# First stage of a two-layer cross-attention kernel: max units, row maxima and first scores of step 0 placed one chunk pair earlier

### Which function is being tuned?

```python
q = shape(layernorm(x) @ wq, T)          # T = 256, 16 heads of 16
k = shape(ctx @ wk, S)                   # S = 4096
v = shape(ctx @ wv, S)
scores = einsum('bhtd,bhsd->bhts', q, k) + bias       # relative-position bias
weights = softmax(scores, axis=-1)
x = x + transpose(einsum('bhts,bhsd->bhtd', weights, v)) @ wo
# then: selective scan, channel mix, masked cross-attention over the same
# context, time mix, quantised gated MLP, each added to x
```

### What does the change do?

The units of step 0 run beside pairs 3 to 6 instead of 4 to 7. `at_dve_top` stands ahead of VectorE's part of chunk (7,0), `at_pe_rows` after the second key half of that chunk, `at_act_rows` after ScalarE's part of it, and the first two scores and their bias inside chunk (7,1). Step 0's rows go to PSUM bank 3. The query load of group 0 goes ahead of the store of chunk (2,1) in the sync engine's queue, where it stood behind it. GpSimd's writes of ones to `Kz` move one pair earlier. Two copies in `at_dve_top`, in every step, become reductions over an axis of length 1. Seven units of step 1 stay after pair 7.

```diff
         def rows_bank(L, k):
-            return UBANK[(rows_before(L, k) + k) % 3]
+            return UBANK[(rows_before(L, k) + k) % 3] if L or k else 3
...
-            e.tensor_copy(mparts[:, 0, :], mneg[:, :]).then_inc(sem("at_top"), 1)
+            e.tensor_reduce(mparts[:, 0, :], mneg[:, :].unsqueeze(2), AX.X, ALU.max).then_inc(sem("at_top"), 1)
...
-            e.tensor_copy(mparts[:, 1, :], mres[:, :]).then_inc(sem("at_top"), 1)
+            e.tensor_reduce(mparts[:, 1, :], mres[:, :].unsqueeze(2), AX.X, ALU.max).then_inc(sem("at_top"), 1)
...
         def early_units(do, e, i, s, cuts):
-                    u = UNITS // 4 * (i - 4) + 8 * s + k
+                    u = UNITS // 4 * (i - 3) + 8 * s + k
...
# at_pe, at_dve, at_act: the top, rows, first scores and bias of step 0 only for L == 1
...
# sync engine
+                if i == 2:
+                    q_load(sp, 0, 0)
                 kv_store(sp, 0, i, 1)
...
-                if i == 2:
-                    q_load(sp, 0, 0)
...
# GpSimd: at_pool_ones with pairs 3 to 6, after the wait for q_stored
...
# ScalarE
                     kv_act(act, i, s)
+                    if (i, s) == (7, 0):
+                        at_act_rows(act, 0, 0)
...
# VectorE
-            for i in range(4, 8):
+            for i in range(3, 7):
                 for s in range(2):
                     kv_dve(dve, 0, i, s, early_units(at_dve_unit, dve, i, s, (0, 2, 5, 6, 8)))
+            at_dve_top(dve, 0, 0)
+            kv_dve(dve, 0, 7, 0)
+            kv_dve(dve, 0, 7, 1, lambda place: at_dve_bias(dve, 0, place - 1) if 1 <= place <= 2 else None)
...
# TensorE
-            for i in range(4, 8):
+            for i in range(3, 7):
                 for s in range(2):
                     kv_pe(pe, 0, i, s, early_units(at_pe_unit, pe, i, s, (0, 2, 4, 6, 8)))
+            kv_pe(pe, 0, 7, 0, lambda place: at_pe_rows(pe, 0, 0) if place == 2 else None)
+            pe.wait_ge(sem("at_ones"), B * HG)
+            kv_pe(pe, 0, 7, 1, lambda place: at_pe_scores(pe, 0, 0, place) if place < 2 else None)
```

More of the change, by code:

```diff
@@ L578, in at_pe_rows @@
             e.wait_ge(sem("at_mparts"), at_count(L, k, 1, 1))
-            e.wait_ge(sem("at_seen"), at_count(L, 0, UNITS, rows_before(L, k) + 1))
+            e.wait_ge(sem("at_seen"), at_count(L, 0, UNITS, rows_before(L, k) + 1) if L or k else UNITS + 3)
             for hh in range(HG):
@@ L805, in at_pe @@
                     at_pe_unit(e, L, 0, u)
[L806 to L814, removed]
+                for u in range(DONE[L]):
+                    at_pe_unit(e, L, 1, u)
+                at_pe_rows(e, L, 0)
+                e.wait_ge(sem("at_ones"), B * HG * (L + 1))
+                for u in range(DONE[L], DONE[L] + 2):
+                    at_pe_unit(e, L, 1, u)
+                for i in range(2):
+                    at_pe_scores(e, L, 0, i)
+            for u in range((DONE[L] + 2) * L, LEAD[L]):
                 at_pe_unit(e, L, 1, u)
@@ L822, in at_dve @@
                     at_dve_unit(e, L, 0, u)
[L823 to L829, removed]
+                at_dve_top(e, L, 0)
+            for u in range(LEAD[L]):
                 at_dve_unit(e, L, 1, u)
@@ L861, in at_act @@
                 table_of(e, ACT.Exp)
-            at_act_rows(e, L, 0)
+                at_act_rows(e, L, 0)
             for k in range(STEPS):
@@ L1750, in _ @@
             kv_pool(pool, 0, 0, 1)
-            with pool.Fori(1, 4) as i:
+            with pool.Fori(1, 3) as i:
                 for s in range(2):
@@ L1758, in _ @@
                     pool.wait_ge(sem("kv_lo1"), 2 * i + s + 2)
-                    at_pool_ones(pool, s, i - 4)
-                    pool.wait_ge(sem("at_ones"), 2 * (i - 4) + s + 1)
+                    at_pool_ones(pool, s, i - 3)
+                    pool.wait_ge(sem("at_ones"), 2 * (i - 3) + s + 1)
+            for s in range(2):
+                kv_pool(pool, 0, 7, s)
             mask_pool(pool)
@@ L1837, in _ @@
             dve.tensor_scalar(acoef[:, :], acoef[:, :], -1.0, None, ALU.mult).then_inc(sem("c_dve"), 1)
-            with dve.Fori(2, 4) as i:
-                for s in range(2):
-                    kv_dve(dve, 0, i, s)
-            for i in range(4, 8):
+            for s in range(2):
+                kv_dve(dve, 0, 2, s)
+            for i in range(3, 7):
                 for s in range(2):
                     kv_dve(dve, 0, i, s, early_units(at_dve_unit, dve, i, s, (0, 2, 5, 6, 8)))
+            at_dve_top(dve, 0, 0)
+            kv_dve(dve, 0, 7, 0)
+            kv_dve(dve, 0, 7, 1, lambda place: at_dve_bias(dve, 0, place - 1) if 1 <= place <= 2 else None)
             dve.wait_ge(sem("kv_vcopied"), 4 * NCH + 2)
@@ L1889, in _ @@
             kv_pe(pe, 0, 1, 1)
[L1890 to L1893, removed]
+            for s in range(2):
+                kv_pe(pe, 0, 2, s)
+            for i in range(3, 7):
                 for s in range(2):
                     kv_pe(pe, 0, i, s, early_units(at_pe_unit, pe, i, s, (0, 2, 4, 6, 8)))
+            kv_pe(pe, 0, 7, 0, lambda place: at_pe_rows(pe, 0, 0) if place == 2 else None)
+            pe.wait_ge(sem("at_ones"), B * HG)
+            kv_pe(pe, 0, 7, 1, lambda place: at_pe_scores(pe, 0, 0, place) if place < 2 else None)
             pe.wait_ge(sem("at_zero"), 1)
```

### What does the profiler show before the change?

The page is one execution under the profiler, slowest core; times in us unless marked ns, Lnnn a source line. Parts: engine busy times, 40 slices in busy tenths (PEclk is TensorE's granted clock), DMA queues, the critical chain, the costliest instruction groups (busy, mean ns, idle before and its releaser), DMA issues.

```text
span 1310.8 us, 25420 instructions
## 1 busy us (share of the span) xinstructions
PE 1223.3 (93%) x8927; PEld 632.4 (48%) x8927; DVE 1035.8 (79%) x2258; ACT 853.9 (65%) x1142; POOL 648.1 (49%) x364
## 2 busy tenths in 40 slices
PE   7989799999999999979999869999999999998887
PEld 4656444454454456435666521344444444445543
DVE  3347899999999982269999659788888888875676
ACT  3444367667767766456777264589889889895513
POOL 2236513322390040029999136477777777775600
PEclk9999899999999999999999975699999999998998
DMA  6887696576655501106666778145345354400000
GB/s 203 288 262 236 180 205 149 135 174 170 139 127 111 99 6 67 41 0 194 209 200 199 187 197 166 19 81 99 77 88 95 71 99 86 80 1 25 1 1 17
DMA packets 98926, 156.82 MB, mean 120 GB/s; under 512 B 9552, under 2 KB 56400, under 8 KB 98304
## 3 DMA queue, kind: packets, MB, share of 16 engines
q1 hardware_dynamic: 95600, 147.65, 45.5%
q10 hardware_dynamic: 3216, 7.71, 2.0%
HBM read 112.37 MB, written 42.95 MB: 118 GB/s over the span
## 4 chain that ended last, share of the span: by engine, by line
PE 71%; DVE 9%; issue 7%; ACT 5%; DMA 3%; POOL 2%; SPq 2%; ACTq 0%; POOLq 0%; DVEq 0%
PE PS L623 17%; PE PS L573 16%; PE PS L604 16%; PE PS L322 6%; PE PS L313 5%; DMA v_ones<-Pz 2%; ACT Pz L745 2%; PE PS L1033 2%; DVE Pz L666 2%; PE PS L597 1%; PE PS L452 1%; ACT Pz L743 1%; SPq L300 1%; PE PS L894 1%; DVE Kz L1152 1%
## 5 line engine op out<-in xcount | busy, mean ns | idle before, releaser
L745 ACT ACTIVATE Pz<-PS 128x1024 f32<-128x1024 f32 x488 | 475.7, 1021 | 162.4 <-PE PS L604 156.8
L573 PE MATMUL PS<-Kz,Qz 96*128 96x512 bf16 x1024 | 370.8, 402 | 21.0 <-DMA Qz<-q_parts 10.4
L666 DVE CUSTOM_DVE_ANT_0 Pz<-PS,Tz 128x512 bf16<-128x512 f32 x512 | 334.2, 689 | 50.4 <-PE PS L573 49.0
L763 POOL TENSOR_TENSOR Pz<-Pz 128x1024 int32<-128x1024 int32 x128 | 303.1, 2369 | 130.1 <-ACT Pz L745 129.6
L604 PE MATMUL PS<-Qz,Kz 99*128 99x256 bf16 x2048 | 316.0, 275 | 9.7 <-ACT Pz L743 3.0
L663 DVE TENSOR_REDUCE mx<-PS 128x1 f32<-128x512 f32 x448 | 289.6, 686 | 22.7 <-PE PS L573 22.0
L623 PE MATMUL PS<-Pz,Vz 128*17 128x256 f32 x4096 | 272.8, 384 | 2.6 <-POOL Pz L763 2.4
L604 PEld LDWEIGHTS PS<-Qz,Kz 99*128 99x128 bf16 x2048 | 189.8, 98 | 130.0 <-issue 41.7
L573 PEld LDWEIGHTS PS<-Kz,Qz 96*128 96x128 bf16 x1024 | 99.5, 98 | 182.7 <-DVE mx L666 74.7
L623 PEld LDWEIGHTS PS<-Pz,Vz 128*17 128x17 f32 x4096 | 94.3, 97 | 144.8 <-issue 77.0
L1218 POOL TENSOR_SCALAR Tz<-Pz 128x1024 bf16<-128x1024 int32 x16 | 58.1, 3628 | 151.7 <-DMA Pz<-in_mask_pieces 151.7
(11 more groups left out here) (228 smaller groups left out, 1327.5 us busy)
## 6 DMA issues: line engine op xcount, KB each, us to landing
k_parts<-Pz SPq DMA_DIRECT2D x192, 128.0 KB
Kz<-k_parts SPq DMA_DIRECT2D x64, 384.0 KB, 4.8
Kz<-k_parts SPq DMA_DIRECT2D x64, 256.0 KB, 5.6
Vz<-v_ones SPq DMA_DIRECT2D x56, 272.0 KB, 6.0
v_ones<-Pz SPq DMA_DIRECT2D x16, 544.0 KB, 3.9
Kz<-k_parts SPq DMA_DIRECT2D x64, 128.0 KB, 5.9
Pz<-in_mask_pieces SPq DMA_DIRECT2D x16, 512.0 KB, 7.0
Pz<-in_ctxT SPq DMA_DIRECT2D x16, 512.0 KB, 3.7
```

Source lines behind the costliest of these rows:

```text
L573: e.matmul(PS[:, unit_bank(L, k, u) if bank is None else bank, :], Qz[0:ROWS, o:o + 128], Kz[b][0:ROWS, hh, c * CH:c * CH + CH], start=Tru ...
L666: e.tensor_tensor_reduce(junk[:, u % 3, :], ps, masks[:, tt, c * CH:c * CH + CH], 1.0, LOWEST, ALU.add, ALU.max, to).then_inc(sem("at_seen ...
L745: m = e.activation(probs(i), PS[:, 2 * (i % 2):2 * (i % 2) + 2, :].rearrange("p a n -> p (a n)"), ACT.Exp)
L763: e.tensor_tensor(to, to, shown[:, i // 2:i // 2 + 1, :].broadcast_to([128, HG, T]), ALU.mult)\
```

### How long did it take before?

| what | before |
|---|---|
| time, median of 3 runs | 1310.87 us (1310.12 to 1314.37) |
| the profiled execution: own time, span | 1312.64 us, 1310.8 us |
| busy share of the span: TensorE, VectorE, ScalarE, GpSimd | 93%, 79%, 65%, 49% |
| mean granted TensorE clock | 0.959 |
| chain of waits, by engine | TensorE 71%, VectorE 9%, issue 7%, ScalarE 5%, DMA 3% |

### What was expected?

The prediction took TensorE to bound the chunk pairs, but not the tail behind them. Shorter tail -5.4, queries +5.4, clock +4 and key quarters +5.4 gave +9.4 us, so 1320 us, range 1309 to 1328.

### What happened to the run time?

Slower: a run takes 1.6% more time than it did.

| what | before | after |
|---|---|---|
| time, median | 1312.62 us (4 runs, 1310.12 to 1315.21) | 1334.30 us (4 runs, 1330.62 to 1339.27) |
| ratio, 95% interval | | 1.0156 (1.0129 to 1.0182) |
| profiled execution: own time, span | 1312.64 us, 1310.8 us | 1334.05 us, 1332.3 us |
| mean granted TensorE clock | 0.959 | 0.949 |

What follows compares the result with a forecast made beforehand.

Steps and rivals of the forecast that it cites:

- The wait for the queries: Ahead of pair 3's first unit: TensorE stands about 11.5 us, about 6 of earlier waits vanish, so 5.4 us lost.
- The waits for key quarters: At the start of pairs 4 to 6: key loads land up to 3.3 us late, taken as 1.8 a pair, 5.4 us lost.
- The clock: Behind the long idle stretch in pair 3: TensorE's clock drops, ten microseconds at half speed, some 4 us lost.
- The stretch behind the last pair: Between pair 7 and step 0's own units: about 8 us won, 2.7 given back inside pair 7, 5.4 net gain.

### Why was the prediction right in direction and too small?

The main cause of the 21.7 us: with the max units one chunk pair earlier, the first unit of each pair is reached before the data it reads has come back from DRAM, TensorE runs its list in order and stands (22.5 us in four waits), and each time its clock falls to the lower of its two levels for the next 5.5 to 6.0 us (11.5 us in all). With constants in place of queries and keys in those units the kernel took 1307.3 us in place of 1334.3.

- **The wait for the queries: right mechanism, and a size that came out by errors against each other.** The forecast let TensorE stand about 11.5 us ahead of the first unit of pair 3, until 74.3 us, for a net loss of 5.4 once the 6 us of waits for value copies that this removes are taken off. Measured: 11.3 us, until 72.9, against 6.1 us that are gone, so 5.2 net. The six loads began earlier than forecast (63.2 us, not 64.5) and were issued quicker (2.9 us, not 4.9), but they landed slower (7.2, not 5.7); and TensorE arrived at 61.6, not at 62.4. From 62.4 to 74.3 is 11.9 us besides, not 11.5. The key quarter of this pair, which the forecast did not count, landed at 71.3: by that, queries in place from the start would have saved only 1.6 us there.
- **The waits for key quarters: right mechanism, size halved.** The arithmetic from the rows gave 3.3 us a pair, and the forecast then took 1.8 "with a lighter queue", 5.4 in all. Measured: 3.8, 3.5 and 4.0 us, 11.3 in all. The queue was lighter (DMA share about 0.6 in place of 0.8) and the last of three key loads still took 6.5 to 7.1 us to land. The discount had no row behind it. With the key quarters not waited for, the kernel took 1316.2 us in place of 1334.3.
- **The clock: this is the step that failed most.** The forecast charged one fall, 4 us, to the long wait of pair 3, and none to the short waits of pairs 4 to 6, without a reason given. All four made the clock fall: the stretch of 16 to 17 products behind each wait took 7.3, 7.2, 7.2 and 7.0 us where the same work takes 4.3 elsewhere, 11.5 us in all (3.0 for the long wait, 8.5 for the three short ones). With idle products filling the same waits the granted clock stayed at 1.00 and the kernel took 1324.0 us, 10.4 less. The Trainium skill, "TensorE: Matmul & The Clock Gate", section "Loop structure matters more than you think", sets a loop whose matmuls stay back to back against one with a long wait for a DMA between them, whose matmuls run cold. By that rule, the trace agrees: the granted clock was 0.56 and 0.59 behind the first two waits.
- **The stretch behind the last pair: gain too high.** Forecast: 8 us won behind pair 7, some of it from a clock no longer low there, 2.7 given back inside it, 5.4 net. By the traces the stretch is 6.3 us shorter (15.2 in place of 21.5) and 2.5 were added inside the pair (1.2 rows and scores, 0.9 a wait for ScalarE, 0.4 two units moved), 3.8 net. The low clock was not gone:

```profile
179.71:193.17 13.46, 10.40 (x48) 3.87 (x47) 10.02 (x24) 6.54 (x14) 1.98 (x2) 0.75 0.66 163
```

  These are the us behind the last value products, with a granted clock of 0.75, the column before the DMA share. And half of the 6.3 is not the moved top, rows and scores: with these left behind the last pair and the rest of the change in place the stretch was 18.3 us, 3.2 shorter than before. The forecast left the two reductions out of its sum; with only them and the early query load changed, the kernel before gained 2.6 us (0.8 to 4.5).

The terms as measured: -3.8 + 5.2 + 11.3 + 11.5, less 1.0 that the changed run was ahead, are 23.2 us at step 0 against 23.4 in the traces; the forecast had -5.4 + 5.4 + 5.4 + 4, so 7.5 of the miss are the clock, 5.9 the key quarters and 1.6 the stretch behind the last pair. The rival, that the rows and scores beside the last pair or the reordered store are to blame, fell: with the units moved and those parts left behind the last pair the kernel took 1337.3 us, and with only the early query load and the reductions 1310.7.

### What carries over to other kernels?

Work moved earlier in an engine's list is only as early as its operands: for each item that moves, add the issue of its last load and the landing as that stretch of the trace shows it, and compare with the time at which the engine will get there; where the figure is over, keep it whole. On TensorE, price each wait twice, as idle time and as the products behind it at the lower clock (here about 3 us a wait), also where the wait is only 3.5 us. Look too at what stands ahead of a load in its queue: here the key loads of pair 4 went out at 88.6 us behind stores that began at 82.9, in a queue that had issued nothing for 11.7 us. Moving these loads ahead of the stores is the first thing to try before the units move; no run did. And try the cheap parts (here the reductions) by themselves.

### What did the runs show of the hardware that was not expected?

- Waits of almost one length went both ways. In the kernel before, a wait of 3.60 us that began at 66 us left the granted clock at 1.00 (the window from 60 to 80 us). In the kernel before with only the early query load and the reductions, the same wait, 3.69 us, had the value products behind it take 3.78 us in place of 1.99:

```profile
69.62 1.99 PE L322 MATMUL PS<-Tz 128*128 128x256 f32 x8 [3.60 <-ACT Pz L355]
...
70.84 3.78 PE L322 MATMUL PS<-Tz 128*128 128x256 f32 x8 [3.69 <-ACT Pz L355]
```

  In the changed kernel the products behind waits of 3.50, 3.76 and 4.00 us all slowed like this. With constants in the early units even a wait of 1.9 us, half a us of work and a wait of 0.4 us were followed by value products of 3.35 us. So much the same wait costs about 3 us in one execution and nothing in another, which may be part of why runs of one kernel differ by 5 to 10 us here; that was not tried.
- In the kernel before, a copy of 128x8 elements took 3.33 us beside a memset of GpSimd that lasts 3.51; a reduction with the same input and output took 0.16 us with the same memset starting. The Trainium skill, "SBUF — State Buffer", section "Who interferes with whom", has it that a copy or cast can take the port pair that VectorE shares with GpSimd, so that the later of the two stands still, and that a reduction never does on this chip; by that rule, the trace agrees. Of a two-input operation (`tensor_tensor`) with both inputs in SBUF that section of the Trainium skill says that it contends with GpSimd's reads. By that rule, the trace agrees: such a subtraction took 0.56 us in the changed kernel, and ended as GpSimd's own subtraction did, against 0.17 in the kernel before:

```profile
164.59 1.16 POOL L397 TENSOR_TENSOR Pz<-Pz 128x512 bf16<-128x512 f32 x1 [1.12 <-ACT Pz L360]
...
165.21 0.56 DVE L705 TENSOR_TENSOR mres<-mneg,mparts 128x8 f32<-128x8 f32 x1
```
